# Edge counts computed beside the feed-forward products, and one basis turn placed before the second layer's last statistics

**Profile.** How to read it: one execution, slowest core, us unless ns; L and a number is a source line. 1 busy time by engine, 2 the same in 40 slices (tenths; PEclk the granted TensorE clock), 3 DMA queues, 4 the chain that set the end, 5 groups by cost and what they waited for, 6 DMA issues and landing times.

```text
span 1668.0 us, 17269 instructions
## 1 busy us (share of the span) xinstructions
PE 1299.0 (78%) x5676; PEld 852.1 (51%) x5677; DVE 969.5 (58%) x1554; ACT 335.2 (20%) x477; POOL 599.4 (36%) x430
## 2 busy tenths in 40 slices
PE   3798378689886899757776776889999970797896
PEld 3554244435443874536775433546666550564564
DVE  7541567834444200129994857389898796997000
ACT  2202011221004310431113000431322300510410
POOL 5776755436641100025770000134362700450310
PEclk8899678899797899769999899999999995798798
DMA  7227567747642000010110000154637377434000
GB/s 238 60 56 251 173 212 234 243 129 259 174 119 100 1 12 0 18 25 28 40 41 5 26 0 0 79 189 139 239 115 250 116 240 264 151 129 136 0 0 31
DMA packets 78647, 188.57 MB, mean 113 GB/s; under 512 B 12990, under 2 KB 16027, under 8 KB 75268
## 3 DMA queue, kind: packets, MB, share of 16 engines
q1 hardware_dynamic: 56740, 116.21, 20.7%
q0 software_dynamic: 18928, 52.64, 11.4%
q10 hardware_dynamic: 2928, 19.01, 2.9%
HBM read 165.70 MB, written 22.03 MB: 113 GB/s over the span
## 4 chain that ended last, share of the span: by engine, by line
PE 37%; DVE 23%; issue 18%; DMA 7%; POOL 5%; ACT 4%; another core or an unknown queue 2%; DVEq 2%; SPq 1%; ACTq 0%; POOLq 0%
DVE aux L1375 13%; PE ps L1511 10%; POOL etab_d L663 5%; PE ps L1480 4%; PE ps L1651 4%; DMA att<-in_L_gnn_basis 3%; PE ps L1622 3%; PE ps L1742 3%; PE ps L1832 2%; PE ps L1578 2%; PE ps L1823 1%; DMA xs<-in_x 1%; PE ps L1501 1%; PE ps L1604 1%
## 5 line engine op out<-in xcount | busy, mean ns | idle before, releaser
L1375 DVE SCALAR_TENSOR_TENSOR aux<-att,attb,aux 128x1024 f32<-128x1024 f32 x160 | 268.7, 1737 | 27.5 <-DMA att<-in_L_gnn_basis 26.5
L712 POOL DMA_INDIRECT fT<-u_d,dstx x84 | 101.1, 1204 | 160.7 <-DMA u_d<-bT 87.7
L1511 PE MATMUL ps<-wA,hn 128*128 128x512 f32 (+1 forms) x480 | 133.3, 440 | 5.9 <-issue 5.9
L1375 DVE SCALAR_TENSOR_TENSOR aux<-wA,attb,aux 128x1024 f32<-128x1024 f32 x80 | 118.7, 1523 | 7.1 <-DMA wA<-in_L_gnn_basis 7.0
L718 POOL TENSOR_TENSOR aux_r<-aux,hT_r 128x640 fp32r<-128x640 f32 x12 | 22.7, 1926 | 275.2 <-ACT hT_r L920 275.2
L663 POOL DMA_INDIRECT etab_d<-aux,edge x80 | 96.6, 1208 | 45.2 <-issue 44.1
L1622 PE MATMUL ps<-work,hT 128*128 128x512 f32 x168 | 97.9, 675 | 13.9 <-DVE work L1229 8.0
L1511 PEld LDWEIGHTS ps<-wA,hn 128*128 128x128 f32 x480 | 73.7, 193 | 65.4 <-issue 65.4
L1511 PE MATMUL ps<-aux,wA 128*128 128x512 f32 (+1 forms) x320 | 92.4, 452 | 7.0 <-issue 3.5
L1708 PE MATMUL ps<-work_r 128*128 128x256 f32 x280 | 70.9, 293 | 21.8 <-DVE wA_r L1315 21.8
L1742 PE MATMUL ps<-work,fT 128*128 128x512 bf16 x168 | 62.0, 413 | 28.4 <-issue 25.0
(11 more groups left out here) (374 smaller groups left out, 2880.5 us busy)
## 6 DMA issues: line engine op xcount, KB each, us to landing
att<-in_L_gnn_basis SPq DMA_DIRECT2D x80, 512.0 KB, 4.0
wA<-in_L_gnn_basis SPq DMA_DIRECT2D x40, 512.0 KB, 4.0
work<-early_d ACTq DMA_DIRECT2D x9, 1024.0 KB, 8.8
wA<-in_L_gnn_W_self SPq DMA_DIRECT2D x6, 1024.0 KB
early_d<-work SPq DMA_DIRECT2D x4, 1024.0 KB
wA<-in_L_gnn_W SPq DMA_DIRECT2D x1, 4096.0 KB
work<-in_L_gnn_W SPq DMA_DIRECT2D x1, 4096.0 KB, 13.6
adj_d<-aux SPq DMA_DIRECT2D x1, 3200.0 KB, 11.3
```

Source lines behind the costliest of these rows:

```text
L712: pool.indirect_dma_start(out=ringu[:, t % 12, :], out_offset=None, in_=u_d, in_offset=bass.IndirectOffsetOnAxis(ap=dstx[:, t:t + 1], axis ...
L1375: dve.scalar_tensor_tensor(acc[:, r, part], bas[u % 3], attb[:, l, bass.ds(i * 3 + (u // 2 + r * NBASE), 1)], acc[:, r, part], ALU.mult, A ...
L1511: last = pe.matmul(o[:, at:to], lhsT, rhs[:, at:to], start=n == 0, stop=n == len(pairs) - 1)
```

**Old kernel.**

| | before |
|---|---|
| time, median of 3 runs | 1669.79 us (1663.82 to 1672.21) |
| profiled execution, its own time | 1670.2 us |
| its span in the profile | 1668.0 us |
| TensorE busy | 1299.0 us (78%) |
| VectorE busy | 969.5 us (58%) |
| GpSimd busy | 599.4 us (36%) |
| ScalarE busy | 335.2 us (20%) |
| chain that ended last | TensorE 37%, VectorE 23%, issue 18%, DMA 7% |
| mean DMA rate | 113 GB/s |

**Task.**

```python
x = x + _L0_gnn_ref(h, ...)   # attention; h1 + gelu(h2 @ W1 + b1) @ W2 + b2
x = x + _L1_gnn_ref(h, ...)   # edge filters, segment_sum, two small products
x = x + _L2_gnn_ref(h, ...)   # h = relu(feat @ W_init.T)
    for l in range(3):
        fwd_neigh = _mean_agg(h, src, dst, n) @ W_fwd[l].T    # sum / max(degree, 1)
        bwd_neigh = _mean_agg(h, dst, src, n) @ W_bwd[l].T
        h = relu(concat(h, fwd_neigh, bwd_neigh) @ W_self[l].T)
x = x + _L3_gnn_ref(h, ...)   # twice:
    w = einsum('rb,bio->rio', att, basis)                     # 2 relations, 30 bases of 512x512
    msg = where(edge_type == 0, (sigmoid(x_j @ gate0) * x_j) @ w[0], (sigmoid(x_j @ gate1) * x_j) @ w[1])
    out = segment_sum(msg, row) + x @ root + bias
```

**Modification.** The counts move to the feed-forward part. `ffn1` and `ffn2` now share one PSUM bank (the last 512 columns), `ffn1` in 32 half-width pieces, and the other seven banks hold the counts: relation 0 beside `ffn1`, relation 1 beside `ffn2`. The destination one-hot is the one that the attention already has (`hot`), and the relation's mask is multiplied into the source one-hot, so VectorE writes one matrix for a tile instead of two, into two buffers of four. The finished counts go to memory and come back after the edge sums. The second feed-forward weight is loaded in eight parts into columns of the first that are done with, and the small weights of layer 1 are loaded after `ffn2` instead of after `ffn1`. The basis loads start when layer 1's edge sums close; one turn of `combine` stands before the last products of layer 1, and two turns of the second round, not four, stand before the third layer's statistics.

```diff
+def count_units(half):
+    return range(2 * NB4 * half // 32, 2 * NB4 * (half + 1) // 32)
+def count_groups(point):
+    return range(NB4 * max(point - 1, 0) // 19, NB4 * point // 19)
...
-                     ("ln2T", K4, "act"), ("ffn1", 16, "act"), ("ffn2", NC, "dve")] + LATER,
+                     ("ln2T", K4, "act"), ("ffn1", 32, "act", BANK7), ("ffn2", NC, "dve", BANK7)] + LATER,
...
-        relr = bT[:, 0:2 * NT].rearrange("p (r t) -> p r t", r=2)
+        flag = sb("flag", [P, 2, NT])
...
-        hotS = work[:, 6400:6400 + 12 * NP // 2].bitcast(BF16).rearrange("p (s n) -> p s n", n=NP)
-        hotD = fT[:, 0:12 * P // 2].bitcast(BF16).rearrange("p (s n) -> p s n", n=P)
+        hotS = work[:, 5632:5632 + 8 * NP // 2].bitcast(BF16).rearrange("p (s n) -> p s n", n=NP)
+        counted = work[:, 8192:8192 + NC * NP].rearrange("p (i n) -> p i n", n=NP)
...
-            sp.dma_start(w1s, a["L0_gnn_W1"].rearrange("(k p) n -> p k n", p=P)).then_inc(s_w1, 16)
-            sp.wait_ge(s_agg, 1)
-            sp.dma_start(w2s, a["L0_gnn_W2"].rearrange("(k p) n -> p k n", p=P)).then_inc(s_w2, 16)
+            for k in range(K4):
+                sp.dma_start(w1s[:, :, k, :], a["L0_gnn_W1"][k * P:(k + 1) * P].rearrange("p (j n) -> p j n", n=P)).then_inc(s_w1, 16)
+            for j in range(0, 16, 2):
+                sp.wait_ge(s_job, plan.number("ffn1", 2 * j + 3))
+                sp.dma_start(w2s[:, j:j + 2], a["L0_gnn_W2"][j * P:(j + 2) * P].rearrange("(j p) n -> p j n", p=P)).then_inc(s_w2, 16)
+            for r in range(2):
+                sp.wait_ge(s_adj, r + 1)
+                sp.dma_start(adj_d[:, NC * NP * r:NC * NP * (r + 1)], counted.rearrange("p i n -> p (i n)")).then_inc(s_adj_out, 16)
...
-            sp.wait_ge(s_job, plan.number("o2", NC - 1))
-            sp.dma_start(raw, a["L2_gnn_W_init"].rearrange("(k p) n -> p k n", p=P)).then_inc(s_rawin, 16)
-            sp.wait_ge(s_adj, 2)
-            sp.dma_start(adj_d, aux[:, 0:6400]).then_inc(s_adj_out, 16)
-            sp.wait_ge(s_free, 1)
-            sp.wait_ge(s_mean, 2)
+            sp.wait_ge(s_agg, 2)
...
-            pool.wait_ge(s_job, plan.number("ffn1", 15))
+            pool.wait_ge(s_job, plan.number("ffn2", NC - 1))
...
+            pool.wait_ge(s_agg, 2)
+            pool.wait_ge(s_adj_out, 32)
+            pool.dma_start(aux[:, 0:6400], adj_d).then_inc(s_adj_in, 16)
+            pool.dma_start(raw, a["L2_gnn_W_init"].rearrange("(k p) n -> p k n", p=P)).then_inc(s_rawin, 16)
...
-                act.wait_ge(s_job, plan.number("ffn1", j))
-                act.activation(g1T[:, j, :].rearrange("p (c n) -> p c n", c=2), plan.slot(ps, "ffn1", j).rearrange("p (c n) -> p c n", c=2)[:, :, 0:NP // 2],
-                               ACT.Gelu, bias=b1c[:, j:j + 1]).then_inc(s_by_act, 1)
+                for c in range(2):
+                    act.wait_ge(s_job, plan.number("ffn1", 2 * j + c))
+                    act.activation(g1T[:, j, c * NP // 2:(c + 1) * NP // 2], plan.slot(ps, "ffn1", 2 * j + c)[:, 0:NP // 2],
+                                   ACT.Gelu, bias=b1c[:, j:j + 1]).then_inc(s_by_act, 1)
+            for r in range(2):
+                act.wait_ge(s_counts, r + 1)
+                if r:
+                    act.wait_ge(s_adj_out, 16)
+                act.activation(counted[:, :, 0:D], ps[:, 0:NC * D].rearrange("p (c n) -> p c n", n=D), ACT.Copy)
+                act.activation(counted[:, :, D:NP], ps[:, NC * D:NC * D + NP].rearrange("p (c n) -> p c n", n=P), ACT.Copy).then_inc(s_adj, 1)
...
+            def source_hots(r, groups):
+                for g in groups:
+                    n = r * NB4 + g
+                    k = n % 2
+                    dve.wait_ge(s_hs_used[k], n // 2 + 1)
+                    for j in range(4):
+                        at = slice(4 * g + j, 4 * g + j + 1)
+                        last = dve.tensor_scalar(hotS[:, 4 * k + j, :], iota16[:, :], srcf[:, at], flag[:, r, at], ALU.is_equal, ALU.mult)
+                    last.then_inc(s_hs[k], 1)
+            made = 7
+            source_hots(0, range(made))
+            for i in range(8):
+                rest_of_w1([8 + i])
+                upto = min(NB4, 7 + 13 * (i + 1) // 10)
+                source_hots(0, range(made, upto))
+                made = upto
+            source_hots(0, range(made, NB4))
             dve.wait_ge(s_resid, 1)
-            stats(3, xs, add_sums("ffn2", xs))
+            add_ffn = add_sums("ffn2", xs)
+            def add_counted(m):
+                for point in range(4 * m, 4 * m + 4):
+                    source_hots(1, count_groups(point))
+                return add_ffn(m)
+            stats(3, xs, add_counted)
...
-            dve.nop().then_inc(s_free, 1)
-            for r in range(2):
-                with dve.Fori(0, NB4 // 3) as i:
-                    for k in range(3):
-                        dve.wait_ge(s_hs_used[k], i + (r * NB4 // 3 + 1))
-                        for j in range(4 * k, 4 * k + 4):
-                            at = bass.ds(i * 12 + j, 1)
-                            dve.tensor_scalar(hotS[:, j, :], iota16[:, :], srcf[:, at], None, ALU.is_equal)
-                            last = dve.tensor_scalar(hotD[:, j, :], iota16[:, 0:P], relr[:, r, at], None, ALU.is_equal)
-                        last.then_inc(s_hs[k], 1)
...
-            combine(0, 0, NBASE // 3)
+            combine(0, 0, 1)
+            dve.wait_ge(s_z, 3)
+            dve.scalar_tensor_tensor(oT[:, 0, :], oT[:, 0, :], 0.0, tz, ALU.max, ALU.add).then_inc(s_ssp, 1)
...
+            combine(0, 1, NBASE // 3 - 1)
             dve.wait_ge(s_rel_out, 16)
-            combine(1, 0, 4)
+            combine(1, 0, 2)
             def add_h(m):
                 dve.wait_ge(s_by_act, plan.by[:plan.number(f"L{LAYERS - 1}", m)].count("act"))
...
             stats(5, xs, add_h)
-            combine(1, 4, NBASE // 3 - 4)
+            combine(1, 2, NBASE // 3 - 2)
...
+            def open_counts():
+                for m in range(7):
+                    pe.matmul(ps[:, 512 * m:512 * (m + 1) if m < 6 else NC * NP], hot[:, NT, :], hot[:, 0:4, :].rearrange("p t d -> p (t d)")[:, 0:512 if m < 6 else NC * NP - 3072],
+                              start=True, stop=False)
+            def close_counts():
+                for m in range(7):
+                    last = pe.matmul(ps[:, 512 * m:512 * (m + 1) if m < 6 else NC * NP], hot[:, NT, :], hot[:, 0:4, :].rearrange("p t d -> p (t d)")[:, 0:512 if m < 6 else NC * NP - 3072],
+                                     start=False, stop=True)
+                last.then_inc(s_counts, 1)
+            def count(r, g, tiles):
+                n = r * NB4 + g
+                k = n % 2
+                four = pe.value_load(tchunk[0:1, g:g + 1], min_val=0, max_val=NC ** 4 - 1)
+                pe.wait_ge(s_hs[k], n // 2 + 1)
+                for j in tiles:
+                    c = four // NC ** j % NC
+                    pe.matmul(ps[:, bass.ds(c * D, D)], hot[:, 4 * g + j, :], hotS[:, 4 * k + j, 0:D], start=False, stop=False, skip_group_check=True)
+                    last = pe.matmul(ps[:, bass.ds(c * P + NC * D, P)], hot[:, 4 * g + j, :], hotS[:, 4 * k + j, D:NP], start=False, stop=False, skip_group_check=True)
+                if 3 in tiles:
+                    last.then_inc(s_hs_used[k], 1)
+            for used in s_hs_used:
+                pe.nop().then_inc(used, 1)
+            for k in range(K4):
+                plan.wait_taken(pe, plan.number("ln2T", k) - 1)
+            open_counts()
             for j in range(16):
                 pe.wait_ge(s_w1_rest, j + 1)
-                plan.open(pe, "ffn1", j)
                 for c in range(2):
-                    o = plan.slot(ps, "ffn1", j)[:, 512 * c:512 * c + NP // 2]
+                    plan.open(pe, "ffn1", 2 * j + c)
+                    o = plan.slot(ps, "ffn1", 2 * j + c)[:, 0:NP // 2]
                     nodes = slice(c * NP // 2, (c + 1) * NP // 2)
                     for k in range(K4):
-                        upper, rest = w1_ring[j % len(w1_ring)][:, k, :], w1_rest[:, k, j * P:(j + 1) * P]
+                        upper, rest = w1_ring[j % len(w1_ring)][:, k, :], w1_rest[:, j, k]
                         for n, (w, h) in enumerate(((upper, hT_r), (upper, h2_rest), (rest, hT_r))):
                             last = pe.matmul(o, w, h[:, k, nodes], start=k == n == 0, stop=(k, n) == (K4 - 1, 2))
-                last.then_inc(s_job, 1)
-            pe.wait_ge(s_w2, 16)
-            plan.wait_taken(pe, plan.number("ffn1", 15) - 1)
+                    last.then_inc(s_job, 1)
+                    for u in count_units(2 * j + c):
+                        count(0, u // 2, (0, 1) if u % 2 == 0 else (2, 3))
+            close_counts()
+            plan.wait_taken(pe, plan.number("ffn1", 31) - 1)
+            pe.wait_ge(s_w2, 16 * 8)
             for m in range(NC):
```

(151 more changed lines are left out.)

**After the run.** New time over old: 0.9714, so faster.

| | before | after |
|---|---|---|
| time, median | 1667.95 us (10 runs) | 1620.72 us (9 runs) |
| ratio of after to before, 95% interval | | 0.9714 (0.9688 to 0.974) |
| span of the profiled execution | 1668.0 us | 1616.0 us |
| TensorE busy | 1299.0 us (78%) | 1266.0 us (78%) |
| VectorE busy | 969.5 us (58%) | 946.9 us (59%) |

What follows compares the result with a forecast made beforehand. TensorE was taken to bound the feed-forward products and count loop, VectorE's basis turns the stretch from about 1090 to 1531 us. -117 + 95 + 10 - 15 = -27 us on 1669.8: likeliest 1643 us, range 1612 to 1670.

Steps and rivals of the forecast that it cites:

- Taking away the loop: Between second-layer statistics and third-layer products: removing the separate count loop saves about 117 us.
- What comes back in the feed-forward part: Both feed-forward products: count work moved beside them adds 95 us, as 60 + 20 + 15.
- The 60 us: Feed-forward products: 42 groups of count products are at least 60 us of TensorE matmuls.
- The 20 us: Feed-forward products: 63 chunk-number readings, worth 41 us fully exposed, half hidden behind queued matmuls, so 20 us.
- had been put down at 15: Feed-forward part: opening and closing, second weight's late end and counts copy before table transposes cost some 15 us together.
- The early basis turn delays the second layer's tail by 10 us: Second layer's tail: loads starting at the edge sums' close and sharing queues with counts and initial weight cost some 10 us.
- 15 us gained behind the means: From the means to reading O0, the last layer's first-round output: fewer VectorE basis turns gain 15 us.
- a turn saved, at most 22 us: Behind the means: one VectorE basis turn of twenty goes, at most 22 us each from 441 us for twenty.
- the 9.55 us wait for its first load: Behind the means: the wait for the removed basis turn's first load, 9.55 us, goes too.
- some 15 us of VectorE waiting at the third layer's statistics: Third layer: with two turns ahead, statistics meet TensorE's end of the layer, but VectorE then waits some 15 us.
- The strongest way to be slower: Both feed-forward products: exposed readings and single-bank turnarounds plus fetch waits cost 40 us beyond the sum, about 1683 us; slower overall 0.12.

**Why the prediction was right, and where its steps missed.**

The direction and the range held: 1643 us with 1612 to 1670 was forecast, 1620.7 us measured. The forecast sum of -27 us was some 20 us short of the measured -47, since one term was far too large.

The main cause of the gain is the move of the counts: the stretch between the second layer's statistics and the means fell from 165.2 to 50.8 us, and the part up to layer 1's edge sums grew by only 67.0 us. It grew so little because TensorE's register work for the counts (reading the packed chunk number, splitting it, forming addresses) takes no time of its own among the feed-forward matmuls: with the counts alone between the two products the kernel took 1650.6 us against 1620.7. With all basis turns put back and the counts left beside the products it took 1608.6 us, 57 us under before, so the move, with the loads that start at the edge sums, accounts by the medians for the whole gain and 12 us more.

- **Taking away the loop, forecast 117 us: right.** The trace has 114.4 us. The argument, that the tail of the layer norm would remain and nothing else had been hiding behind the loop, held.
- **What comes back in the feed-forward part, forecast 60 + 20 + 15 = 95 us: this is the step that failed.** It measured 67.0 us. The 60 us took a group's matmuls from the lone loop (about 1.4 us) and treated that as the matmuls' own time; among queued matmuls a group takes 1.08 us, 45 us for 42. The 20 us supposed that half of the readings of the chunk number stay exposed; none does. With the chunk number read once, which also forms nearly all addresses once, the first product with its counts took 93.79 us against 93.76. The same edit took 21.4 us off the counts when they stood alone between the products. What is left of the 67.0 us, about 22 us, had been put down at 15: the trace has 7.3 us of matmuls that open and close the sums, 1.2 us of idle time ahead of the second product, whose last weights were requested at 638.9 us and took some 3.5 us, 3.0 us of waiting for the copy, and by an estimate some 7 us of turnaround in the single bank; the rest is not told apart. The forecast mistook the sequencer's time for the matmuls' time.
- **The early basis turn delays the second layer's tail by 10 us: right, a little small.** It was 14.7 us. The loads were issued only at the close of the edge sums (970.78 us), the first operation on them started at 978.31 us after a wait of 10.9 us, and VectorE waited 4.9 us more for a load before it reached the softplus at 997.96 us.
- **15 us gained behind the means: the number came out (17.6 us), the reason only in part.** The forecast set a turn saved, at most 22 us, and the 9.55 us wait for its first load against some 15 us of VectorE waiting at the third layer's statistics. Between the kernels before and after these sizes fit: VectorE spent 22 us less in basis operations and in clearing their sums, waited 9.6 us less for loads and for the store (42.0 to 32.4), and waited 15.1 us for the third layer's output. The wait for the first load, though, was 6.0 us and not 9.55, since VectorE cleared its sums meanwhile. And the moved turns earned little of the gain. With all turns as before and the loads started early the stretch already took 426.5 us instead of 441.4, so 14.9 of the 17.6 us come without them: 7.3 us of it are shorter waits for loads and for the store, and in 7.9 us the same basis operations ran shorter, for which no cause is shown. The wait at the statistics was taken as the small price of a gain. It is a loss: with four turns ahead of the statistics again the kernel took 1602.3 us, 18 us less than the change. TensorE's 58 us of idle time in the kernel before, while it waited for these statistics, were no cost, since VectorE's turns set when the output of the last layer's first round could be read; the earlier statistics left TensorE idle for 41 us on the far side of its work.
- **The strongest way to be slower, every reading and turnaround exposed and the unrolled code fetched late: it did not come about.** In the first product TensorE waited for ScalarE to empty the single bank ten times, 1.5 us in all. In the second it was busy for 91.99 of 92.00 us.

**What to carry to other kernels.**

Work whose cost is register work on TensorE's sequencer is cheap among long static matmuls and dear in a loop of its own: price it by the columns of its matmuls if it will stand behind a queue, and by the period of the loop only if it stands alone. When one engine's whole sum of work sets a date, idle time on another engine before that date is no cost, and a step that makes the deciding engine wait is one, however much earlier it lets the other start. And a change in several parts should be timed by its parts: here, by the medians, one part gave 57 us and the placing of the turns took 12 away.

**What the runs showed of the hardware that was not expected.**

- For one group of four tiles with register addresses, the lone loop takes 2.02 us, the loop without register work 1.42 us (set by VectorE), and the group among feed-forward matmuls 1.08 us.
- A masked one-hot, with a compare and a multiply by two per-partition scalars, costs VectorE little more than the plain one: 0.44 us in the mean in the kernel with the counts alone and one reading, against 0.38 us in the loop before. It stands in for two matrices: one follows the next after 0.36 us (76 of them took 27.38 us), where the plain one and the narrow destination one took 0.46 us a tile together (953.09 to 953.54 in the kernel before).
- Giving all 32 halves of the first product one PSUM bank costs little as long as something else fills the turnaround. TensorE waited 1.5 us in all for ScalarE to empty it, where each emptying takes 0.53 us. With the restarts it is some 7 us, an estimate: 93.8 us for the product with its counts, less 58.9 us for the product before, 22.7 us for 21 groups, 4.3 us for opening and closing the sums and 1.2 us of idle time at the end.
